# Projecting tiles 4 to 7 before the first feed-forward of a small language-model tower, with the second table block moved one step later

### What is the reference?

```python
h = tok_b + sum(Wt[k][ctx[..., k]] for k in range(4))      # 8192 tokens x 1024, four gathered rows each
y = layernorm(h) @ Win.T + bin                             # 128 channels, sequences of 512
for L in range(4):
    y = y + sconv(silu(layernorm(y))) * sc_lin[L]          # recurrence along the sequence
    y = y + W2[L] @ silu(W1[L] @ layernorm(y) + b1[L]) + b2[L]
h = h + layernorm(y) @ Wout.T + bout
out = h + layernorm(h) @ (ffn_W + sum of 16 low-rank products).T + ffn_bias
```

### What was edited?

`direct(1)` is moved to the head of step 1, ahead of the feed-forward, which takes the place that it has in all other steps. Halves 2 and 3 (block 1) are moved from the end of step 0 to step 1, ahead of the feed-forward's matmuls, and so is ScalarE's copy of block 1. VectorE takes the statistics of tiles 4 to 7 first in step 1, and doubles the tables of cosines and sines just ahead of the low half of the feed-forward's input.

```diff
@@ -63,7 +63,7 @@
 ]
 STATS = [[-2, -1], [], [], [0], [1], [2], [3], [4, 5]]
 STATS_FIRST = [[], [], [], [], [], [0, 1], [2, 3], [4, 5]]
-HALVES = {0: ([], [], [0, 1, 2, 3]), 1: ([4, 5], [], [6, 7]), 2: ([8], [], [9, 10, 11]), 3: ([12], [], [13, 14, 15]), 4: ([16], [], [17])}
+HALVES = {0: ([], [], [0, 1]), 1: ([2, 3, 4, 5], [], [6, 7]), 2: ([8], [], [9, 10, 11]), 3: ([12], [], [13, 14, 15]), 4: ([16], [], [17])}
 BLOCKS = {1: [2, 3], 2: [4, 5], 3: [6, 7], 4: [8]}
 DIRECT = {(0, 5): [8, 9], (0, 6): [10, 11]}
 EARLY_PROJECTED = {5: [0], 6: [1], 7: [2, 3]}
@@ -661,16 +661,19 @@
                     if r.n == 1 and k >= 2:
                         act.wait_ge(e_out, 2 * (tau - 2) + 1)
                         nc.scalar.dma_start(out[bass.ds((tau - 2) * P, P), 0:HV], h2[k % 2][:, 0:HV]).then_inc(s_out[k % 2], 16)
-                    if r.layers and not r.ffn_first(k) and not (r.first and k == 1):
+                    if r.first and k == 1:
+                        direct_copied(TPS, STEPS - 1)
+                    if r.layers and not r.ffn_first(k):
                         x_conv()
                     if r.first and k == 0:
                         weights_high()
                         table_block(0)
-                        table_block(1)
                     if r.ffn(k):
                         act.wait_ge(f_zT, uf + 1)
                         after(act, f_f1, 4 * uf)
                         nc.scalar.activation(fzh[:, :], TF[:, :], ACT.Copy, scale=ZUP).then_inc(f_zh, 1)
+                    if r.first and k == 1:
+                        table_block(1)
                     for i in r.lora_early(k):
                         dense_high(i)
                     if r.last(k):
@@ -730,9 +733,6 @@
                         nc.scalar.activation(G[:, tiles[0]:tiles[-1] + 1, VOCAB:WIDE], TC[:, 0:P * len(tiles)].rearrange("p (t d) -> p t d", d=P), ACT.Copy).then_inc(s_dg, 1)
                     if r.end(k) and (k == 0 or r.ffn_first(k)):
                         end_high()
-                    if r.first and k == 1:
-                        direct_copied(TPS, STEPS - 1)
-                        x_conv()
                     for i in r.at(LORA_MID, k):
                         dense_high(i)
                     for b in r.at(BLOCKS, k):
@@ -816,7 +816,7 @@
 
                 pe.wait_ge(s_bp, 1)
                 if s == 1:
-                    pe.wait_ge(f_g, FC)
+                    pe.wait_ge(s_mx, 1)
                     pe.wait_ge(c_h, 1)
                 direct_tiles(range(TPS * s, TPS * s + TPS))
 
@@ -955,20 +955,6 @@
                     if r.ffn_first(k):
                         z_ffn()
                     if r.first and k == 1:
-                        z_ffn()
-                        pe.wait_ge(s_w2, 16)
-                        pe.wait_ge(f_zl, uf + 1)
-                        pe.wait_ge(s_mx, 1)
-                        up(0)
-                        up(1)
-                        up(2)
-                        down(0)
-                        up(3)
-                        down(1)
-                        down(2)
-                        down(3).then_inc(f_f2, 1)
-                        pe.wait_ge(f_y, uf + 1)
-                        turn(TF, fy, TPS).then_inc(f_yT, 1)
                         direct(1)
                     if dense and r.last(k):
 
@@ -979,7 +965,7 @@
                         pe.wait_ge(s_max, 2)
                         turn_max(wmaxp)
                         spread_max(1)
-                    if r.ffn(k) and not r.ffn_first(k) and not (r.first and k == 1):
+                    if r.ffn(k) and not r.ffn_first(k):
                         z_ffn()
                     if dense and not r.ffn_first(k):
                         end_half(0, VC // 2 if r.last(k) else 0)
@@ -996,13 +982,15 @@
                     if r.first and k == 6:
                         spread_max(2)
                         pe.wait_ge(s_mx, 2)
-                    if r.ffn(k) and not (r.first and k == 1):
+                    if r.ffn(k):
                         pe.wait_ge(f_zl, uf + 1)
                         up(0)
                         up(1)
                         if r.ffn_first(k):
                             z_last()
                         up(2)
+                        if r.first and k == 1:
+                            pe.wait_ge(s_w2, 16)
                         down(0)
                         if r.end(k) and k == 0:
                             project()
@@ -1271,11 +1259,6 @@
                         z_ffn()
                         stats_last()
                     if r.first and k == 1:
-                        z_ffn()
-                        low_halves(True, False)
-                        doubled(SEQ // 4, cm, sm_, 1, DEPTH)
-                        doubled(SEQ // 2, cm2, sm2, 1, 2)
-                        ffn_sum()
                         for t in range(TPS, STEPS):
                             tile_stats(t)
                     if layers and k < 2:
@@ -1321,7 +1304,7 @@
                             stats_last()
                         if layers:
                             z_conv()
-                        if ffn and not (r.first and k == 1):
+                        if ffn:
                             z_ffn()
                     if r.last(k) and not r.ffn_first(k):
                         shift_last()
@@ -1471,6 +1454,9 @@
                     else:
                         if end:
                             end_sum()
+                        if r.first and k == 1:
+                            doubled(SEQ // 4, cm, sm_, 1, DEPTH)
+                            doubled(SEQ // 2, cm2, sm2, 1, 2)
                         if r.first and k in (2, 3):
                             doubled(SEQ // 2, cm2, sm2, k, k + 1)
                             V.nop().then_inc(s_turns, 1)
@@ -1485,7 +1471,7 @@
                         for i in r.lora_early(k):
                             lora_sum(i)
                         if not r.ffn_first(k):
-                            low_halves(not (r.first and k == 1), True)
+                            low_halves(True, True)
                         for i in r.lora_early(k):
                             lora_low(i)
                         if layers:
```

### What does the profiler show before the change?

How to read it: one execution, slowest core, us unless ns; L and a number is a source line. 1 busy time by engine, 2 the same in 40 slices (tenths; PEclk the granted TensorE clock), 3 DMA queues, 4 the chain that set the end, 5 groups by cost and what they waited for, 6 DMA issues and landing times.

```text
span 1678.9 us, 21317 instructions
## 1 busy us (share of the span) xinstructions
PE 1517.4 (90%) x6963; PEld 785.9 (47%) x6963; DVE 1341.5 (80%) x3224; ACT 528.3 (31%) x714; POOL 941.0 (56%) x973
## 2 busy tenths in 40 slices
PE   3478867879999999999999999999999999999999
PEld 3344443434544455445544554455545544455444
DVE  7545477688888888998899888988898899888443
ACT  3212242242333333343333333333333333222200
POOL 5724465757886666676666666666756674222100
PEclk9789978979999999999999999999999999999999
DMA  9995999816786677757775778577847782000001
GB/s 227 225 293 178 283 255 293 243 27 124 139 146 113 119 156 144 133 100 154 140 146 104 143 141 159 100 145 142 157 91 148 140 165 54 26 26 26 32 38 51
DMA packets 84910, 231.82 MB, mean 138 GB/s; under 512 B 9016, under 2 KB 21568, under 8 KB 83904
## 3 DMA queue, kind: packets, MB, share of 16 engines
q0 software_dynamic: 41472, 147.87, 49.8%
q1 hardware_dynamic: 41600, 79.45, 13.1%
q10 hardware_dynamic: 1728, 3.15, 0.5%
HBM read 192.68 MB, written 54.55 MB: 147 GB/s over the span
## 4 chain that ended last, share of the span: by engine, by line
PE 55%; DVE 13%; POOL 11%; DMA 10%; issue 7%; ACT 3%; SPq 0%; POOLq 0%; DVEq 0%; ACTq 0%
PE FO L932 9%; PE FO L933 9%; PE FO L934 9%; PE TF L950 8%; POOL G L439 3%; DMA G<-comb_hi,idx_hi 3%; DMA G<-tok_wt,idx_sb 2%; PE FW L756 2%; PE TF L756 2%; PE TC L756 2%; DMA G<-tok_w 2%; ACT fg L713 2%; PE FO L807 2%; PE F1a L853 2%; POOL conv L555 2%
## 5 line engine op out<-in xcount | busy, mean ns | idle before, releaser
L932 PE MATMUL FO<-we,ezT 128*128 128x512 f16 x1024 | 389.3, 380 | 0.0
L933 PE MATMUL FO<-we,ezT 128*128 128x512 f16 x1024 | 389.2, 380 | 0.0
L934 PE MATMUL FO<-we,ezT 128*128 128x512 f16 x1024 | 389.0, 380 | 0.0
L950 PE MATMUL TF<-fg,w 128*128 128x512 f32 x512 | 241.6, 594 | 0.0
L439 POOL DMA_INDIRECT G<-comb_hi,idx_hi x96 | 155.6, 1621 | 59.1 <-DMA G<-comb_hi,idx_hi 32.3
L659 ACT ACTIVATE conv<-TC,par 128x512 f32<-128x512 f32 x64 | 49.8, 777 | 423.7 <-PE TC L756 423.7
L1369 DVE TENSOR_TENSOR_SCAN conv<-sm,conv 128x512 f32<-128x512 f32 x128 | 174.6, 1405 | 10.1 <-POOL conv L555 9.9
L439 POOL DMA_INDIRECT G<-comb_lo,idx_sb x80 | 138.4, 1730 | 78.0 <-DMA G<-comb_lo,idx_sb 38.0
L439 POOL DMA_INDIRECT G<-tok_wt,idx_sb x80 | 131.9, 1649 | 52.9 <-DMA G<-tok_wt,idx_sb 37.6
L713 ACT ACTIVATE fg<-F1a,b1p,sm 128x512 f32<-128x512 f32 x128 | 99.5, 778 | 184.2 <-PE F1a L855 183.8
L934 PEld LDWEIGHTS FO<-we,ezT 128*128 128x128 f16 x1024 | 100.4, 98 | 121.4 <-issue 1.1
(11 more groups left out here) (234 smaller groups left out, 2934.4 us busy)
## 6 DMA issues: line engine op xcount, KB each, us to landing
out<-AR SPq DMA_DIRECT2D x58, 256.0 KB, 4.6
out<-oh SPq DMA_DIRECT2D x58, 256.0 KB, 4.5
we<-tok_w SPq DMA_DIRECT2D x8, 1024.0 KB, 16.4
G<-tok_w SPq DMA_DIRECT2D x8, 1024.0 KB, 16.0
comb_hi<-tok_wt SPq DMA_DIRECT2D x8, 1024.0 KB, 28.1
comb_lo<-tok_wt SPq DMA_DIRECT2D x8, 1024.0 KB, 31.2
we<-ffn_wt SPq DMA_DIRECT2D x4, 1024.0 KB, 7.9
ptab<-AR SPq DMA_DIRECT2D x8, 256.0 KB, 9.6
```

Of the source, the lines that this page charges most:

```text
L932: mm(FO[:, o], zh, we[:, v, 0, o], start=v == 0, stop=False)
L933: mm(FO[:, o], zh, we[:, v, 1, o], start=False, stop=False)
L934: last = mm(FO[:, o], zl, we[:, v, 0, o], start=False, stop=v == VC - 1)
L950: return mm(TF[:, :], w2[:, Lf, c, :], fg[:, c, :], start=c == 0, stop=c == FC - 1)
```

### How long did it take before?

| | |
|---|---|
| median of 3 runs | 1684.49 us (1680.21 to 1684.54) |
| profiled execution | 1680.73 us, span 1678.9 us |
| PE busy | 1517.4 us, 90% |
| DVE busy | 1341.5 us, 80% |
| POOL busy | 941.0 us, 56% |
| ACT busy | 528.3 us, 31% |
| chain that ended last | PE 55%, DVE 13%, POOL 11%, DMA 10%, issue 7% |

### What happened to the run time?

Run time went down by 0.54%.

The changed kernel takes 1675.85 us (median of 7 runs, 1672.74 to 1676.57), the kernel before 1683.91 us (median of 7, 1680.21 to 1684.54). The ratio is 0.9946, 95% interval 0.9936 to 0.9956: 9.1 us less, 7.4 to 10.8. The two profiled executions took 1680.73 and 1676.57 us and so differ by 4.2 us only; the one of before is among the fastest of its kernel and the one of after among the slowest of its own. The stretches are therefore read from the profiles and the totals from the ratios.

The account below looks back on a forecast made before the run. TensorE is busy nine tenths and more from round 1, so only round 0's end counts, set by TensorE's step and table-block loads. In all 6 to 11 us, perhaps a third lost: 1684.5 - 7 = 1677.5 us, between 1671 and 1684.

Parts of the forecast that it names:

- The two waits in step 1: TensorE's waits of 2.75 us behind half 1 for block 1 and 1.71 us before the first up product go: 4.5 us.
- The slow starts: TensorE, halves 2 to 5: four halves in a row have one slow start where two pairs each had one, giving 1.5 us.
- The load of block 4: Round 0: issued about 12 us earlier, so a shorter queue for block 6 and most of its 5.12 us wait gone.
- A third lost later: Later waits of round 0 move along, with perhaps a third of the 6 to 11 us lost, leaving 7 us.
- The counter-case: Tile 7's last gather lands late, holding direct(1), later loads and copies: 1686 us; slower by over 0.3% given 0.08.

### Why was the prediction right, and which of its steps were off?

**The outcome and the main cause.** Forecast were 1677.5 us (1671 to 1684) and faster; measured were 1675.85 us and a ratio of 0.9946, 9.1 us less. The cause is that round 0, in which TensorE and the loads of table blocks wait for each other, runs earlier on both sides. On TensorE's side step 2 begins at 147.90 instead of 155.39 us, 7.5 us earlier (2.2 of them by chance, see below). On the side of the loads block 4 is issued at 130.28 instead of 143.97 us, into a time in which the DMA engines stood still. The sides are coupled: block 6, for which TensorE waits in step 3, can be issued only when half 8, the first half of block 4, has been multiplied in step 2. So its issue moved along, from 161.88 to 152.77 us, and half 12, which needs it, began at 175.87 instead of 184.89: 9.0 us earlier, of which 7.5 are TensorE's lead and 1.5 the shorter wait. Neither part of the change is enough. With the direct projection first but block 1 left in step 0, block 4's load still went out 9.8 us earlier, but step 2 began only 2.4 us earlier, and the kernel took 0.9984 of the time before, 2.7 us less. With block 1 moved and the feed-forward left first it took 1.0043, because TensorE stood 11.31 us for a weight matrix. With the changed order of TensorE and only block 4's load held back to 142.33 us it took 0.9965, about a third of the gain lost.

**The two waits in step 1: right.** The prediction took off 2.75 us behind half 1 and 1.71 us before the first up product. Both are gone in the trace after.

**The slow starts: 1.0 us in the profiled pair, forecast 1.5.** The prediction counted one slow start less among halves 2 to 5. They took 17.1 us before and 16.1 after; the one slow start that is left is longer (9.07 us for 16 matmuls that take 7.03 at full clock). This term can't be judged closer than that: in three other kernels with the changed order the same halves took 15.6, 14.6 and 14.6 us, and in the kernel before with padding behind them 16.1.

**What was chance.** Of the 7.5 us by which step 2 begins earlier in the profiles, 2.2 are not the change's: half 1 ends at 96.1 instead of 98.3 us, ahead of all moved work. In the eight profiles of this study its eight matmuls took 5.40 us four times, behind pauses of 2.92 to 3.54 us, and 3.70 us four times, behind pauses of 1.44 to 2.56. In the changed kernel with the held load, the same code up to there, they took 5.40. The Trainium skill, page TensorE: Matmul & The Clock Gate, Part 1: The HAM clock gate, says that the array has two clocks, 1.2 and 2.4 GHz, and that the number of slow matmuls differs from run to run. The traces agree: the same eight matmuls took 5.40 and 3.70 us in kernels with the same code up to there, and behind the 5.12 us wait in the kernel before, the weight loads of the matmuls follow each other at 0.86 us, and at 0.43 us where the clock is full. That the total came so near was in part luck: step 2 began 7.5 us earlier instead of 6 and the later loss of a third did not come, while the wait for block 6, of which most of 5.12 us was to go, lost only 1.5.

**The load of block 4: its time right, its effect wrong.** The prediction had block 4 about 12 us earlier (it was 13.7), and concluded that the queue of loads would be shorter when block 6 is wanted, so that most of the 5.12 us wait of half 12 would go. This is the step that failed. The queue was not shorter: block 6 took 23.0 us from issue to landing, against 22.9 before. The wait shrank by 1.5 us only, to 3.59. Those 1.5 us are the time by which block 6 left sooner behind half 8, 0.4 us instead of 2.0, because SyncE issued the finished rows ahead of it in 3.40 us instead of 5.02. With the direct projection alone put first the wait shrank just as much, to 3.63 us, and block 6 again took 23.0. That the early load is still worth something is seen when it is held back: TensorE then waits 5.19 and 0.99 us for block 5, whose halves had been issued at 148.1 and 149.2 us and landed 22.6 and 28.6 us later (11.9 and 13.6 in the changed kernel), and block 6 leaves 13.2 us later than in the changed kernel.

**What padding shows, and what it doesn't.** With 3.4 us more of matmuls at the end of step 1 the kernel before took 0.9999 of its time, and the changed kernel 0.9946, as without (with room for some 3 us either way). With 10.3 us more the changed kernel took 0.9962, so roughly 3 us came through. In all three the wait for block 6 is gone, although block 6 was issued later, because it landed 17.6, 14.6 and 7.2 us after its issue instead of 23; and a TensorE that doesn't pause there keeps its full clock, with eight matmuls in 3.60 us instead of 5.98 or 6.53. So time added just ahead of the crowded stretch is partly paid back by the loads. It doesn't follow that time saved is worth nothing: with the direct projection alone put first, step 2 began 2.4 us earlier and the kernel gained 2.7.

**"A third lost later": not found.** The lead was 9.9 us at the end of step 5 and 8.4 us at the start of round 1 (329.68 against 338.05 us, the last root of a finished sequence), against 9.1 by the ratio. In the profiled pair it fell to 4.2 us in the rounds behind, but that pair is not typical of the medians, and what moves it was not tried.

**The counter-case: near, but it did not come.** The prediction feared that the last gather of tile 7 would hold the direct projection. From the changed kernel, VectorE's statistics of tile 7, and TensorE's first transposes of it:

```profile
104.68 1.29 DVE L1201 BATCH_NORM_STATS2 st_i<-G 128x6 f32<-128x512 f32 x2 [2.76 <-DMA G<-tok_wt,idx_sb]
...
105.69 0.60 PE L756 MATMUL F1a<-ident,G 128*128 128x128 f32 x4
```

VectorE waited 2.76 us for the gather and began at 104.68; TensorE was ready for the tile at 105.69. One microsecond was to spare.

What stays open is why a load takes as long as it does in the full stretch. The first half of block 6 needed 23 us from issue to landing in both kernels, and 14.6 in the changed kernel with 3.4 us of padding, where SyncE's transfer of finished rows ahead of it took 0.62 us to issue instead of 3.40. That the loads ahead had more time to drain there fits these numbers, but no run separates it. The Trainium skill, page DMA: Bandwidth & Descriptors, section Issuing engines are not separate DMA queues, says that transfers started by SyncE, ScalarE and GpSimd run on the same 16 DMA engines and interleave. The trace fits that, with a DMA share of 1.04 to 1.06 between 145 and 185 us while loads and gathers are both under way, but no run here takes the gathers away, so their part isn't separated.

### What carries over to other kernels?

Where an engine waits for a load in a saturated stretch, ask first what allows the load to be issued, and then how long it takes to land. Here the same engine's earlier work allowed it, so a saving ahead of it moved the load along (7.5 us earlier on TensorE, 9.1 us on the issue), while 2.9 MB moved into an empty stretch before it did not shorten the 23 us that it took to land. Put down the wait as shorter only if one of the two terms changes. A hole in the transfers is still worth filling: with the load held out of it about 3 of the 9.1 us were lost, through a wait for another block. Adding useless work in front of the wait is a cheap test of how much slack there is, but not of what a saving would bring, since here the loads landed sooner after their issue when time was added. And the two halves of a reordering can each be worth little alone, or cost time: here 2.7 us less and 7.2 us more, against 9.1 us less together.

### What did the runs show of the hardware that was not expected?

A pause of TensorE cost up to nearly twice its length: 3.59 us of waiting in the changed kernel, and 2.9 us more for the eight matmuls behind it (6.53 us instead of 3.60). It need not: with the direct projection alone put first, a wait of 3.63 us at the same place was followed by eight matmuls in 3.67 us.

The time from issue to landing of one and the same 1 MB load, the first half of block 6, went from 7.2 to 23.0 us with what was under way before it: 23.0 in the changed kernel, 14.6 with 3.4 us more of TensorE's work ahead of it, 7.2 with 10.3 us more.

In the full stretch the issue of a small transfer can itself be slow. For the copy of a block's rows (256 KB) SyncE took 0.5 to 2.0 us ahead of that stretch, 5.02 us in the kernel before at 156.81, and 10.35 us in the kernel with the held load at 155.59, so a large load behind it in program order leaves late although its buffer is free: 2.0 us late in the one, 12 us in the other.
